# Score stacks by TensorE, B and C rows by broadcast DMA, and a fixed order of steps in a two-layer block kernel

## The edit

The order of each engine is a literal list. Parts of queries and keys are spread to 48 rows for each of two heads (six products of parts, plus two rows for the maximum) by products with a 0/1 matrix, and ScalarE copies them from PSUM; `fill` products, whose result nobody reads, stand in TensorE's list. The causal mask for the maxima is added by a product; VectorE takes plain maxima of two heads at once. Rows of B and C go to DRAM and are read back to 128 partitions by DMA into three buffers; GpSimd multiplies with C. Layer 1 makes its scores once, exponentiates them and turns the result on TensorE; ScalarE and VectorE copy half of the turned tiles each. Preparation of the layer 1 bias moves to GpSimd, and the first two norms share one power.

```diff
+    "PE": """
+        bvec fill:4 turnhh fill:1 turnx:0 qk:0,0 projv:0,0 qk:0,1 fill:7 stack:0,0,0 stack:0,0,1 fill:2 stack:0,0,2
...
+                def fill(n):
+
+                    pe.wait_ge(pool_const, POOL_CONSTANTS)
+                    for _ in range(n):
+                        nc.tensor.matmul(ps[:, OUT_BANK, :].rearrange("p (c t) -> p c t", c=4), ident_bf[:],
+                                         ident_bf[:].unsqueeze(1).to_broadcast([P, 4, P]), start=True, stop=True,
+                                         skip_group_check=True)
...
-                    for i in range(PARTS):
-                        sync.wait_ge(q_parts[l], PARTS * a + i + 1)
-                        for j in range(i * PARTS, (i + 1) * PARTS):
-                            sync.dma_start(sQ[l][HD * j:HD * (j + 1), :, qs], qpart[i]).then_inc(done, 16)
...
+                def spread_pair(l, a, t):
...
+                    for i in range(3):
+                        nc.tensor.matmul(ps[:, bank, 0:HW], spread[r, e, 1, i, :], kpart[i][r, ks], start=(i == 0),
+                                         stop=(i == 2), skip_group_check=True)
...
+                def read_pair(l, a, t):
+                    act.wait_ge(stack_ps[l], PAIRS * a + t + 1)
...
+                def rows_in(m):
+
+                    sync.wait_ge(bc_written, 16)
+                    if m >= BC_BUFS:
+                        sync.wait_ge(c_used, m - BC_BUFS + 1)
+                    row = bass.AP(tensor=scr_bc.tensor, offset=m * T, ap=[[0, P], [N * T, 2], [1, T]])
+                    sync.dma_start(bc_buf[:, m % BC_BUFS], row).then_inc(bc_loaded[m % BC_BUFS], 16)
...
-                    nc.vector.tensor_tensor(h_buf[:, m % 3, :], h_buf[:, m % 3, :], ps[:, BC_BANK, :],
-                                            ALU.mult).then_inc(c_used, 1)
...
+                    nc.gpsimd.tensor_tensor(h, h, bc_buf[:, m % BC_BUFS, 1, :], ALU.mult).then_inc(c_used, 1)
...
+                            ins = nc.vector.tensor_reduce(maxq[:, t // 2, t % 2, i % HT, :],
+                                                          ps[:, bank:bank + 2, c:c + keys_of(0, i)], AX.X, ALU.max)
...
+                            ins = nc.tensor.transpose(ps[:, bank + j, tile(w)], biased_s[f % 4][:, j, tile(w)], ident[:])
...
+                    nc.vector.tensor_copy(probs1[a][t // 2 % 2][:, 2:4, 0:n], ps[:, bank:bank + 2, 0:n])\
+                        .then_inc(turned[1], 1)
```

More of the change, by code:

```diff
@@ L17 @@
 EPS = 1e-5
-PARTS = 3
-VW = 16
+VW = 9
 WSLOTS = 8
+Q_PARTS = ((0, 1, 3), (2, 4), (5,))
+K_PARTS = ((0, 2, 5), (1, 4), (3,))
 MIDS = 16
-POOL_CONSTANTS = 7
+SB = 4
+BC_BUFS = 3
+POOL_CONSTANTS = 4
 FAR = 1 << 20
@@ L29 @@
 BC_BANK = 7
[L32 to L72, removed]
-}
@@ L272, in build, with steps @@
+def steps(engine):
+    r = []
+    for word in ORDER[engine].split():
+        name, *at = word.replace(":", ",").split(",")
+        r.append((name, *(int(i) for i in at)))
+    return r
 def build(nc, d, out):
@@ L374, in build @@
         rank = sb("rank", [P, NT, E])
+        ve0, rstd0 = (rank[:, i, :].rearrange("p (n a) -> p n a", n=2) for i in range(2))
+        scale0 = rank[:, 2, 0:NT]
         keep = sb("keep", [P, NT, E])
@@ L523, in build, with fills_for @@
-        ring_at = {s: i for i, s in enumerate(ring_of)}
+        def fills_for(l, a, g):
+            return max(i for i, f in enumerate(fills[l]) if f[0] == a and f[1] // 2 == g) + 1
+        units, pvs = ([], []), ([], [])
+        for a in range(HALVES):
+            for g in range(G):
+                for part in range(a + 1):
+                    units[0].extend((a, g, part, p) for p in range(2))
+                    pvs[0].append((a, g, part))
+                units[1].extend((a, g, 0, p) for p in range(2))
+                pvs[1].append((a, g, 0))
@@ new lines, in build, with blocks, columns @@
+        pv_at = {(l,) + s: i for l in range(2) for i, s in enumerate(pvs[l])}
+        unit_at = {(l,) + s: i for l in range(2) for i, s in enumerate(units[l])}
+        def blocks(l, a, part):
+            if l == 1:
+                n = HT * (a + 1)
+                return [(kt, P * (n - 1 - kt), P) for kt in range(n)]
+            return [(2 * part, 0, HW), (2 * part + 1, HW, P if part == a else HW)]
+        def columns(l, a, part):
+            return sum(w for _, _, w in blocks(l, a, part))
@@ new lines, in probs_for, with probs_free @@
+        def probs_for(l, a, g, part):
+            if l == 1:
+                return probs1[a][g % 2]
+            return probs_diag[g % 2] if part == a else probs_full
+        def probs_free(engine, l, a, g, part):
+            if l == 0 and part < a:
+                if g >= 1:
+                    engine.wait_ge(pv_done[0], pv_at[0, a, g - 1, part] + 1)
+            elif l == 1 and G * a + g < 2:
+                engine.wait_ge(pv_done[0], len(pvs[0]))
+            elif G * a + g >= 2:
+                before = divmod(G * a + g - 2, G)
+                engine.wait_ge(pv_done[l], pv_at[l, before[0], before[1], before[0] if l == 0 else 0] + 1)
@@ new lines, in build, with ring_width @@
+        diagonals = [u for u, (a, g, part, p) in enumerate(units[0]) if part == a]
+        SMALL_STEPS = ("bvec", "turnx", "projv", "turn", "out", "flatT", "attout", "turnh", "route", "wT", "b2", "sout")
+        def ring_width(s):
+            if s[0] in ("qk", "max", "unit", "tp"):
+                return 2
+            return 1 if s[0] in ("gate", "mm1", "stack") or s[:2] == ("bias", 5) else 0
+        small_of, ring_of, ring_at = {}, [], {}
+        for s in steps("PE"):
+            if s[0] in SMALL_STEPS:
+                small_of[s] = len(small_of) + 1
+            w = ring_width(s)
+            if w == 2 and len(ring_of) % 2:
+                ring_of.append(None)
+            if w:
+                ring_at[s] = len(ring_of)
+                ring_of.extend([s] * w)
@@ L536, in ring_wait @@
         def ring_wait(pe, step):
-            i = ring_at[step] - len(RING_BANKS)
-            if i >= 0:
-                s = ring_of[i]
+            before = []
+            for i in range(ring_at[step], ring_at[step] + ring_width(step)):
+                i -= len(RING_BANKS)
+                while i >= 0 and ring_of[i] is None:
+                    i -= len(RING_BANKS)
+                if i >= 0 and ring_of[i] not in before:
+                    before.append(ring_of[i])
+            for s in before:
                 kind, l = s[0], s[1]
@@ L580, in out_bank, with by_group, grouped, values_of @@
         def out_bank(l, a, e):
-            return OUT_BANK if (l, a) == (0, 0) or e % 2 == 0 else BC_BANK
+            return OUT_BANK if e % 2 == 0 else BC_BANK
         wq, wk, wv, wo, wr = (wq0, wq1), (wk0, wk1), (wv0, wv1), (wo0, wo1), (wr0, wr1)
-        BQ, BK = (BQ0, BQ1), (BK0, BK1)
-        sQ, sK = (stackQ, stackQ1), (stackK, stackK1)
         moe_in = (h2T, ownT)
-        NU0 = len(units[0])
-        def order_of(table):
-            for s in order:
-                if s[0] in table:
-                    table[s[0]](*s[1:])
+        def by_group(ap, e):
+            return ap.rearrange("p (i e c j) -> p e c j i", e=2, c=4, j=2)[:, e]
+        def grouped(ap, e):
+            return ap.rearrange("p (c e j i) -> p e c j i", c=4, e=2, j=2)[:, e]
+        def values_of(l, kt, h):
+            at = ((l * NT + key_place(l, kt)) * H + h) * VW
+            return v_mem[:, at:at + 32]
+        def rows_of(j, n=64):
+            return slice(64 * j, 64 * j + n)
+        def order_of(engine, table):
+            for s in steps(engine):
+                table[s[0]](*s[1:])
         with nc.Block() as block:
@@ new lines, in spread_pair @@
+                def spread_pair(l, a, t):
+                    pe.wait_ge(k_mid[l], a + 1)
+                    pe.wait_ge(k_rest[l], a + 1)
+                    pe.wait_ge(q_parts[l], a + 1)
+                    ring_wait(pe, ("stack", l, a, t))
+                    bank, r, e = ring_bank(("stack", l, a, t)), slice(32 * (t % 4), 32 * (t % 4) + 32), t // 4
+                    ks, qs = half(a), queries(l, a)
+                    for i in range(3):
+                        nc.tensor.matmul(ps[:, bank, 0:HW], spread[r, e, 1, i, :], kpart[i][r, ks], start=(i == 0),
+                                         stop=(i == 2), skip_group_check=True)
+                    for i in range(3):
+                        ins = nc.tensor.matmul(ps[:, bank, HW:HW + qs.stop - qs.start], spread[r, e, 0, i, :],
+                                               qpart[i][r, qs], start=(i == 0), stop=(i == 2), skip_group_check=True)
+                    ins.then_inc(stack_ps[l], 1)
@@ new lines, in values, with gate @@
+                def values(l, a):
+                    kT = keys_in(l, a)
+                    small_bank("projv", l, a)
+                    if l == 0:
+                        kT = hT[:]
+                    tokens_times([kT[:, tile(i)] for i in range(kT.shape[1] // P)], wv[l], None)
```

(84 more changed lines are left out.)

1025 lines of the change are left out of this document (452 added, 573 removed).

## The computation

```python
x = L0_attn_x                                    # 4 x 512 x 128
xn = _layernorm(x, axis=-1)
s = _L0_attn_ref(xn, ...)                        # state space: 16 states, 512 steps
g = _silu(_L0_ffn_ref(xn, ...))                  # causal attention, 16 heads of 8, then 8 experts (top 2)
x = x + s * g
xn = _layernorm(x, axis=-1)
s = _L1_attn_ref(xn, ...)                        # attention over 68 offsets with a bias per head, gated
g = _silu(_L1_ffn_ref(xn, ...))                  # 8 experts, 128 -> 512 -> 128 (top 2)
x = x + s * g
...
# state space, each step t:
dA = jnp.exp(dt[:, None, :] * A[None, :, None])
h = dA * h + dt[:, None, :] * bt[:, :, None] * xt[:, None, :]
y = jnp.einsum('bnh,bn->bh', h, ct) + D * xt
```

## Baseline

| What | Before |
|---|---|
| median of 3 runs | 312.4 us |
| profiled execution | 311.57 us |
| its span | 309.7 us (8 cores: 307.9 to 309.7) |
| TensorE, VectorE busy | 221.3 us (71%), 182.0 us (59%) |
| ScalarE, GpSimd busy | 125.4 us (40%), 57.1 us (18%) |
| 4 loads of `bias_kT`, 1024 KB each | 12.4 us from issue to landing |
| 16 loads of `w1s`, 256 KB each | 5.4 us from issue to landing |

### Profiler output for the unedited kernel

How to read it: one execution, slowest core, us unless ns; L and a number is a source line. 1 busy time by engine, 2 the same in 40 slices (tenths; PEclk the granted TensorE clock), 3 DMA queues, 4 the chain that set the end, 5 groups by cost and what they waited for, 6 DMA issues and landing times.

```text
span 309.7 us, 4389 instructions; the slowest of 8 cores (307.9 to 309.7 us)
## 1 busy us (share of the span) xinstructions
PE 221.3 (71%) x1490; PEld 149.7 (48%) x1490; DVE 182.0 (59%) x552; ACT 125.4 (40%) x222; POOL 57.1 (18%) x85
## 2 busy tenths in 40 slices
PE   0462000338897895889698999999886696899894
PEld 0230000213332452247444689879774296797663
DVE  3475000399987739973656465256496754576783
ACT  1201400024333532455964566565443356027460
POOL 2644000003544230310132321004000040000000
PEclk9995555555555555555957999999999579799999
DMA  6019655107350330000000396004796035000000
GB/s 114 0 29 77 65 56 62 18 1 204 97 180 3 89 112 0 0 0 3 0 1 0 57 270 224 3 0 66 89 301 207 5 53 64 2 3 0 12 0 11
DMA packets 15080, 19.18 MB, mean 62 GB/s; under 512 B 4722, under 2 KB 7994, under 8 KB 15058
## 3 DMA queue, kind: packets, MB, share of 16 engines
q1 hardware_dynamic: 14002, 17.32, 25.3%
q0 software_dynamic: 1056, 1.58, 4.6%
HBM read 14.47 MB, written 0.17 MB: 47 GB/s over the span
## 4 chain that ended last, share of the span: by engine, by line
PE 38%; DVE 24%; DMA 13%; SPq 10%; issue 6%; ACT 5%; POOL 3%; DVEq 0%; ACTq 0%; POOLq 0%
PE ps L887 9%; DMA stackK<-probs_all 7%; SPq L621 6%; PE ps L794 6%; DVE ps L1275 6%; PE ps L854 5%; PE ps L771 4%; DMA ssm<-ssm 4%; PE ps L748 3%; SPq L624 3%; DVE ssm L1375 3%; PE ps L858 2%; DVE probs_all L1301 2%; DVE ssm L1367 2%; DVE ssm L1379 2%
## 5 line engine op out<-in xcount | busy, mean ns | idle before, releaser
L887 PE MATMUL ps<-w2s,mid 128*128 128x128 f32 x384 | 60.2, 289 | 0.0
L887 PEld LDWEIGHTS ps<-w2s,mid 128*128 128x128 f32 x384 | 54.4, 200 | 6.2 <-issue 4.0
L1275 DVE CUSTOM_DVE_ANT_0 ps<-ps,mask_q 128x384 f32<-128x384 f32 (+2 forms) x64 | 30.1, 514 | 36.3 <-PE ps L748 36.0
L748 PE MATMUL ps<-stackK,stackQ 72*128 72x384 bf16 (+2 forms) x64 | 24.2, 470 | 33.5 <-DMA stackK<-probs_all 28.6
L854 PE MATMUL ps<-h2T,w1s 128*128 128x256 f32 x128 | 39.2, 421 | 0.2 <-DVE maxq L1275 0.2
L1015 ACT ACTIVATE mid<-ps,rest 128x256 f32<-128x256 f32 x64 | 28.5, 475 | 25.2 <-PE ps L854 25.1
L1153 POOL TENSOR_TENSOR ssm<-ssm 128x512 f32<-128x512 f32 x16 | 20.3, 1266 | 97.5 <-DVE ssm L1379 97.5
L794 PE MATMUL ps<-probs_all,vAug 128*16 128x128 f32 (+1 forms) x384 | 30.0, 403 | 6.4 <-ACT o_sb L986 3.2
L973 ACT ACTIVATE probs_all<-ps 128x512 f32<-128x512 f32 x40 | 23.1, 595 | 24.5 <-PE ps L771 24.1
L748 PEld LDWEIGHTS ps<-stackK,stackQ 72*128 72x128 bf16 x64 | 7.6, 134 | 43.6 <-DMA stackK<-probs_all 30.2
L1046 ACT ACTIVATE ssm<-ssm,negA 128x512 f32<-128x512 f32 x16 | 11.3, 719 | 42.5 <-DVE ssm L1354 29.8
(11 more groups left out here) (200 smaller groups left out, 319.3 us busy)
## 6 DMA issues: line engine op xcount, KB each, us to landing
w1s<-in_w SPq DMA_DIRECT2D x16, 256.0 KB, 5.4
w2s<-in_w SPq DMA_DIRECT2D x16, 256.0 KB, 5.8
bias_kT<-scr SPq DMA_DIRECT2D x4, 1024.0 KB, 12.4
stackQ<-probs_all SPq DMA_DIRECT2D x9, 128.0 KB
stackK<-probs_all POOLq DMA_DIRECT2D x6, 128.0 KB, 10.9
ssm<-ssm POOLq DMA_DIRECT2D x12, 64.0 KB, 4.6
stackQ<-ssm SPq DMA_DIRECT2D x18, 32.0 KB
rest<-in_rest SPq DMA_DIRECT2D x1, 472.0 KB
```

The source lines that it names most:

```text
L748: ins = nc.tensor.matmul(ps[:, ring_bank(("max", l, f)), c:c + n], sQ[l][0:KR, h, tile(i)], sK[l][0:KR, h, T - n:T] if l else sK[l][0:KR, ...
L887: ins = nc.tensor.matmul(ps[:, out_bank(l, a, e), tile(i)], mid[:, m + P * i:m + P * (i + 1)], w2s[:, e, ft, :], start=(ft == 0 and i == 0 ...
L1275: ins = nc.vector.tensor_tensor_reduce(out=o, in0=o, in1=extra, scale=1.0, scalar=LOWEST, op0=ALU.add, op1=ALU.max, accum_out=maxq[:, l, m ...
```

## Measured

Faster: a run takes 18.0% less time than it did.

The kernel after takes 255.9 us against 312.1 us (the median before was 312.4 us); the ratio is 0.8197, with a 95% interval from 0.8161 to 0.8232.

A forecast was written before the change was run, and what follows sets the result against it. The prediction took transfers to bound the kernel up to 62 us and VectorE to set the pace from there to 175 us. Its sum was 312 - 20 - 35 - 5 = 252 us, 8 times in 10 between 230 and 280.

The forecast's parts named there:

- The start: Up to 62 us: about 28 us of stack issue and landing become perhaps 8 us of products and copies, saving 20 us.
- The middle: Between 62 and 175 us: VectorE sets the pace and loses work, TensorE needs little over half its time; 35 us saved.
- GpSimd as a side path: GpSimd takes two passes of 1.27 us per state, 41 us in all, beside work that ends much later.
- The clock as a reason: Filler products run where TensorE idled, so the clock, 0.50 before, was expected to stay high.
- The product with C as a relief of VectorE: After 92 us VectorE loses this product, 12 x 0.687 us, counted within the 35 us saved between 62 and 175 us.
- The cheaper maxima: VectorE loses the mask's addition with accumulator reads (142 ns each) and reads a pair's scores at once; within the 35 us.
- Layer 1: Layer 1 loses DMA stacks and second scores but gains fp32 transposes and their copies: about 5 us saved.
- The way to a slower end: Three row buffers and 12.4 us transfers make sixteen states take 85 us, VectorE waiting: about 320 us; slower by over 2%: 0.07.

## Review

### Why the prediction was right, and where its steps failed

**The outcome.** The forecast was 252 us (230 to 280); the measured 255.9 us lies within. That the sum came so close is luck: its savings of 20, 35 and 5 us measured 34.5, 3.4 and 17.7 us, so two terms were 14.5 and 12.7 us too small and one was 31.6 us too large.

**The main cause, as far as it is shown.** The experts' first product, which opens the largest block of TensorE's work, starts 68.3 us earlier (65.6 instead of 133.9 us). Of that, 34.5 us are the start: scores begin at 23.9 instead of 58.4 us, since the stacks of keys and queries no longer come by DMA. The other 33.8 us are the stretch from there to the experts, whose work on VectorE fell from 63.35 to 33.25 us: nine scans with their products (23.8 us) moved behind the experts' start, and the maxima became cheaper. The transfers are shown by a run: the kernel before, with one of nine row blocks copied in layer 0, took 296.5 us instead of 312.5, some 16 of the 56 us. The rest is read from the traces. That the scans' move is worth its 24 us was not isolated by a run, nor what the literal order of steps gives by itself. The single pieces do not add up to the 56 us, because each was measured in other surroundings.

**The start was put at 20 us.** The prediction took 28 us of issue and landing off the path and charged 8 us for products and copies. The mechanism held and the size did not: the first scores moved by 34.5 us. Yet with the transfers alone taken away the first scores came 29.4 us earlier and only 16 us reached the end; much of the rest went into the step from the experts' first product to the end of layer 0's first half, which grew from 69.5 to 79.4 us; from 134 to 160 us in it TensorE was busy 25.22 of 26 us at a clock of 0.52.

**The middle was put at 35 us, from a high clock and a lighter VectorE.** This is the step that failed. From the first score to the end of layer 0's first half the change saved only 3.4 us (145.0 to 141.6 us): 33.8 us won ahead of the experts, 30.4 us lost behind their start. The attention itself gained more than was forecast: the prediction ended the stretch at 175 us, where the last score product of layer 0 stood (174.4 us), and this product now starts at 95.4 us, which is 44.5 us sooner after the first score. What was missed is that the scans do not vanish when attention gets out of their way; they meet the experts, and now wait for transfers. The last scan moved only from 186.7 to 156.1 us, by less than the start alone gave. Loading the last two rows of B and C ahead of the 4 MB of layer 1's bias instead of behind it brought the kernel after from 255.9 to 243.4 us, so 12.5 us were one position in a queue, 10.7 of them in the step behind the experts' start (99.9 to 89.2 us). What holds the other 19.7 us of that step's loss was not isolated. The Trainium skill, in "DMA: Bandwidth & Descriptors", section "Two DMAs through the same engine are not ordered", says that within one queue of one engine descriptors start in order. The traces agree: VectorE waited 14.73 us for rows queued behind the bias, and 4.6 us at most when they went first.

**GpSimd as a side path.** The prediction gave GpSimd 41 us of passes, beside work that ends much later. They took 47.5 us (22.2 and 25.3 us), and from the experts' start to the end of layer 0's first half they make 39.0% of the chain that ended last: TensorE waited 14.20 us for the last of them, and 3.47 us once the last rows were loaded first.

**The clock as a reason.** In the kernel before, fillers that held the clock at 0.89 instead of 0.50 up to the experts bought nothing (311.7 us). VectorE's work leaves a faster TensorE at most 12 us there, and the fillers themselves made 23.8% of the chain, so what a high clock without them is worth stays open. In the kernel after, without the 49 fillers the clock of the stretch ahead of the experts was 0.69 instead of 1.00, and the time 263.6 us instead of 255.9: there the fillers are worth 7.7 us. The prediction also had the clock stay high and TensorE need little over half its time in the middle. From the experts' start to the end of layer 0's first half the clock was 0.86, and from the first score to there TensorE was busy 110 us, fillers included, after 124 us before.

**The product with C as a relief of VectorE.** It was counted as part of the 35 us. With the last two rows loaded first, the kernel took 243.8 us with this product on VectorE and 243.4 us with it on GpSimd: moving it bought nothing. VectorE's 12.0 us for it were partly time that it else waited for rows (14.1 us of such waits with the product on GpSimd, 8.7 us with it on VectorE).

**The cheaper maxima.** With the maxima read one head at a time again, the stretch up to the experts grew by 7.8 us, from 41.7 to 49.5 us (at a clock of 0.83 instead of 1.00), but the time only by 0.6 to 3.3 us; the later wait for the rows took up the rest.

**Layer 1 was put at 5 us.** From the end of layer 0's first half to the end of the kernel, 106.3 us became 88.6 us, 17.7 us less, of which 8.8 us lie ahead of the end of layer 0's second half. Which part of the change did it is open: the kernel before with one row block in both layers took 304.1 us, against 296.5 us with one in layer 0 alone, but its last stretch ran at a clock of 0.74 instead of 0.93.

**The way to a slower end.** The story was that three buffers and 512 KB transfers of 12.4 us each would hold VectorE for 85 us; how 85 us make 320 us of the whole it does not say. A transfer took 8.3 us in the median, and VectorE waited 23.6 us for rows in all. The danger was rightly named, and these waits are part of what the forecast of the middle lacked.

### What to carry to other kernels

When work is moved off a stretch, find the stretch that it moves into and count it there; a gain ahead of a block is only worth what the block then does not wait for. Fillers that raise the clock were worth 7.7 us in one of these kernels and nothing in the other, so test them before they go into a sum, and count the time that they take themselves. Where small loads that hold a buffer ring share a queue with large ones that are needed later, try the small ones first: here two of them were worth 12.5 us.

### What the runs showed of the hardware that was not expected

A scan on VectorE, with both inputs in SBUF, took 1,206 ns at the least and 2,221 ns at the most in the kernel after. VectorE's timeline of the kernel after:

```profile
104.02 1.22 DVE L1429 TENSOR_TENSOR_SCAN ssm<-ssm,stack_mem 128x512 f32<-128x512 f32 x1
...
113.25 2.18 DVE L1429 TENSOR_TENSOR_SCAN ssm<-ssm,stack_mem 128x512 f32<-128x512 f32 x1
```

GpSimd's timeline of the same stretch:

```profile
105.33 1.27 POOL L1158 TENSOR_TENSOR ssm<-ssm,stack_mem 128x512 f32<-128x512 f32 x1 [2.26 <-DVE ssm L1429]
...
112.71 1.63 POOL L1158 TENSOR_TENSOR ssm<-ssm,stack_mem 128x512 f32<-128x512 f32 x1 [1.56 <-DVE ssm L1429]
114.42 2.07 POOL L1166 TENSOR_TENSOR ssm<-ssm 128x512 f32<-128x512 f32 x1
```

The scan at 104.02 us, with GpSimd waiting, took 1.22 us; the one at 113.25 us, over two passes of GpSimd, took 2.18 us, and these passes 1.63 and 2.07 us. In the kernel before, VectorE's products with a row of B or C, which read one input from PSUM, all took between 670 and 689 ns, and the scans, beside one GpSimd pass for each state, 1,215 to 1,440 ns. The Trainium skill, in "GPSIMD Engine Reference", section "Specifications", has the two engines share SBUF interfaces, with contention where VectorE has two SBUF inputs. The traces agree in these numbers, though no run here isolated it.

A 1,024 KB load of the bias took 12.4 us from issue to landing in the kernel before and 17.8 us in the kernel after, where the loads of rows share its queue; why was not tried.
